# The tail of a two-layer attention and expert kernel: early ranks for tiles 0 to 5, centred rows for the last tile, expert 0 behind the ids

### Which function is being tuned?

```python
x = x + xattn0(layernorm(x), ctx)     # 8 heads of 64; out = a*softmax(q2 k1')v1 + (1-a)*softmax(q1 k2')v2, then @ Wout
x = x + ffn0(layernorm(x))            # top-1 gate over 8 experts with one shared We; rows past CAP0 of an expert get 0
x = x + xattn1(layernorm(x), ctx)     # 8 heads of 64
x = x + ffn1(layernorm(x))

def route(tokens, router_w):          # T = 1024, E = 8, capacity 160
    probs = softmax(tokens @ router_w.T)
    top1_idx, top1_prob = argmax(probs), max(probs)
    order = lexsort((-top1_prob, top1_idx))          # by expert, then by falling probability
    keep = position_in_expert < capacity
    return where(keep, top1_idx, 0)                  # rows that do not fit go to expert 0
def ffn1(tokens):
    e = route(tokens, router_w)
    return relu(tokens @ W1[e] + b1[e]) @ W2[e] + b2[e]
```

### What was edited?

Tiles 0 to 5 form the first group of the ranking, and tiles 6 and 7 are each ranked by themselves, as a row of comparisons against all earlier ones and a column of the earlier ones against them (`later_row`). Tile 7's h_2 is only centred; its reciprocal root is multiplied into the row minimum and into the scale of the exponential, and tile 7's router row comes from a centred, turned copy, with the root multiplied into the logits. The normed row that is stored and used by expert 0 is made afterwards. Logits of tiles 6 and 7 are read in PSUM by VectorE. The copies of `prob_row` go from VectorE to ScalarE. `out0` of tiles 4 and 5 comes after the ids on TensorE, and the `pick_id` products come last before the ids on VectorE. GpSimd makes half of the `b20_x` tiles later, `keep_awake` before the gathers goes from 12 to 5, and 7 are put between the halves of the last attention.

```diff
 # VectorE, in the last step
+                if not nxt:
+                    prob_less(0, G0)
                 if b:
                     divide(0, dl_exp, dl_rec, dl_w, nB, 1.0)
...
+                if not nxt:
+                    centred(h_b[:, :], x1[:, :], mv_b, b_mv, b_h, nA)
                 if b:
                     divide(1, dl_exp, dl_rec, dl_w, nB, 1.0)
 # VectorE, tail
+            def later_row(t):
+                V.tensor_tensor(ahead[:, 0:t, t * P:(t + 1) * P], prob_row[:, t * P:(t + 1) * P].unsqueeze(1).broadcast_to([P, t, P]),
+                                r_prob[:, 0:t].unsqueeze(2).broadcast_to([P, t, P]), ALU.is_le).then_inc(ahead_s, 1)
...
-            normed(h_2[:, :], x2[:, :], mv_2, rstd_2, b2_rstd, b2_h, NT)
+            centred(h_2[:, :], x2[:, :], mv_2, b2_mv, b2_h, NT)
+            choices(1, 0, G0)
...
             ranks_before(0)
             ranks_before(1)
             ranks_before(2)
+            dve.wait_ge(b2_rstd, both(NT) + 1)
+            for par in range(2):
+                dve.wait_ge(dl_mm, NT)
+                V.tensor_reduce(low_last[:, par, :], chunks(s_bank[par]), AX.X, ALU.min).then_inc(low_last_s, 1)
+                dve.wait_ge(low_last_s, par + 1)
+                V.tensor_scalar(low[:, par, :], low_last[:, par, :], rstd_2[:, 1:2], None, ALU.mult).then_inc(dl_low, 1)
...
+            before_earlier(3)
+            divide(0, dl_exp, dl_rec, dl_w, NT, 1.0)
+            normed(rows_all[:, NT - 2, 0:D], rows_all[:, NT - 2, D:2 * D], mv_c, rstd_c, c_rstd, c_h, NT - 1)
+            before_later(3)
+            divide(1, dl_exp, dl_rec, dl_w, NT, 1.0)
...
             stats(rows_all[:, NT - 1, D:2 * D], stat_c, mv_c, c_mv, NT)
-            ranks_before(3)
-            normed(rows_all[:, NT - 1, 0:D], rows_all[:, NT - 1, D:2 * D], mv_c, rstd_c, c_rstd, c_h, NT)
-            ranks_before(4)
-            probabilities(2, NT - 1, NT, rank=5)
-            choices(2, NT - 1, NT, rank=5)
-            ranks_before(6)
-
+            centred(h_c[:, :], rows_all[:, NT - 1, D:2 * D], mv_c, c_mv, c_h, NT)
             dve.wait_ge(row_sb, 3)
             dve.wait_ge(f_prob, 2)
-            V.tensor_scalar(ahead[:, NT - 1, :], prob_row[:, :], r_prob[:, NT - 1:NT], None, ALU.is_lt)
+            before_earlier(G0)
+            tied(G0)
+
+            dve.wait_ge(cl_mm, NT)
+            done(V.tensor_reduce(r_max[:, NT - 1:NT], t_odd[:, 0:E], AX.X, ALU.max))
+            dve.wait_ge(c_rstd, both(NT))
+            V.tensor_scalar(r_less[:, NT - 1, :], t_odd[:, 0:E], r_max[:, NT - 1:NT], rstd_c[:, 1:2], ALU.subtract,
+                            ALU.mult).then_inc(f_less, 1)
+            normed(rows_all[:, NT - 1, 0:D], rows_all[:, NT - 1, D:2 * D], mv_c, rstd_c, c_rstd, h_all_s, NT)
+            prob_sum(3, NT - 1, NT)
+            choice_marks(3, NT - 1, NT)
+            choice_picks(NT - 1, NT)
+            later_row(G0)
+            dve.wait_ge(f_prob, 3)
+            V.tensor_scalar(ahead[:, NT - 1, 0:T - P], prob_row[:, 0:T - P], r_prob[:, NT - 1:NT], None, ALU.is_lt)
+            dve.wait_ge(row_sb, 4)
+            V.tensor_scalar(ahead[:, NT - 1, T - P:T], prob_row[:, T - P:T], r_prob[:, NT - 1:NT], None, ALU.is_lt)
             tied(NT - 1)
-            V.tensor_tensor(ahead[:, 0:NT - 1, T - P:T], prob_row[:, T - P:T].unsqueeze(1).broadcast_to([P, NT - 1, P]),
-                            r_prob[:, 0:NT - 1].unsqueeze(2).broadcast_to([P, NT - 1, P]), ALU.is_le).then_inc(ahead_s, 1)
+            later_row(NT - 1)
+            pick_ids(1, 0, G0)
+            pick_ids(2, G0, NT - 1)
+            pick_ids(3, NT - 1, NT)
 # TensorE, between the scores of the last tile and the ids (after)
+            ranks_of_tile(0)
+            ranks_of_tile(1)
+            ranks_of_tile(2)
+            keep_awake(m0, 4)
+            turn_half(0, dl_w, dl_tmm, NT)
...
+            keep_awake(m0, 3)
+            turn_half(1, dl_w, dl_tmm, NT)
...
+            pe.wait_ge(ob_sb, NT)
+            pe.wait_ge(hid0_sb, 5)
+            join_heads(m0, att_bt, wo, x3_mm)
+            hidden0(6)
+            pe.wait_ge(row_sb, 3)
+            hidden0(7)
+            ranks_of_tile(3)
+            both_copied(dl_tsb, NT)
+            pe.wait_ge(c_h, NT)
+            turn(t_even[:, 0:P], h_c[:, :], ident[:, :]).then_inc(ct_mm, 1)
+            ranks_of_tile(4)
+            ranks_of_tile(5)
+            pe.wait_ge(ct_sb, NT)
+            mm(t_odd[:, 0:E], h_ct[:, :], rw_t[:, :], start=True, stop=True).then_inc(cl_mm, 1)
...
+            ranks_of_later(G0)
+            out0(2, s_even)
+            pe.wait_ge(f_pick, 3)
+            ranks_of_later(NT - 1).then_inc(rank_mm, 1)
             pe.wait_ge(hid0_sb, 12)
-            out0(5, s_odd)
+            out0(3, s_even, y0_mm)
...
             last.then_inc(idx_mm, 1)
+            out0(4, s_odd)
+            out0(5, s_odd)
             out0(6, s_odd)
             out0(NT - 1, s_odd, y0_mm)
-            keep_awake(t_even, 12)
+            keep_awake(t_even, 5)
 # ScalarE
-                                                bias=low[:, par, c:c + 1], scale=-1.0, accum_out=wsum[:, par, c:c + 1])
+                                                bias=low[:, par, c:c + 1], scale=by, accum_out=wsum[:, par, c:c + 1])
```

More of the change, by code:

```diff
@@ L429, in _ @@
             pool.wait_ge(x3_all_s, NT - 2)
-            for t in range(NT - 1):
+            for t in range(4):
                 nc.gpsimd.tensor_tensor(b20_x[:, t, :], rows_all[:, t, D:2 * D], b20_b[:, :], ALU.add).then_inc(b20_x_s, 1)
@@ L433, in _ @@
             pool.wait_ge(x3_s, NT)
-            nc.gpsimd.tensor_tensor(b20_x[:, NT - 1, :], rows_all[:, NT - 1, D:2 * D], b20_b[:, :], ALU.add).then_inc(b20_x_s, 1)
+            for t in range(4, NT):
+                nc.gpsimd.tensor_tensor(b20_x[:, t, :], rows_all[:, t, D:2 * D], b20_b[:, :], ALU.add).then_inc(b20_x_s, 1)
             pool.wait_ge(rows_stored, 16 * NT)
@@ L549, in hidden0, with token_exp @@
                                      bias=b1_t[:, c:c + 1]).then_inc(hid0_sb, 1)
+            def token_exp(r, t0, t1):
+                act.wait_ge(f_less, r)
+                nc.scalar.activation(r_exp[:, t0:t1, :], r_less[:, t0:t1, :], ACT.Exp).then_inc(f_exp, 1)
+            token_exp(1, 0, G0)
             turned(0, dl_tmm, dl_tsb, NT - 1)
@@ L559, in _ @@
             hidden0(2)
[L560 to L566, removed]
+            for c in range(0, C, 2):
+                act.wait_ge(ql_mm, NT)
+                nc.scalar.activation(ql[:, c:c + 2, :], chunks(m0)[:, c:c + 2, :], ACT.Copy, scale=-SCALE).then_inc(ql_sb, 1)
+            exp_half(0, dl_low, dl_tmm, NT - 1, dl_exp, NT, minus_r2[:, :])
+            exp_half(1, dl_low, dl_tmm, NT - 1, dl_exp, NT, minus_r2[:, :])
+            turned(0, dl_tmm, dl_tsb, NT)
+            out_of_psum(ht_all[:, (NT - 2) * P:(NT - 1) * P], m1[:, P:2 * P], ct_mm, ct_sb, NT - 1)
             hidden0(3)
-            turned(0, dl_tmm, dl_tsb, NT)
+            turned(1, dl_tmm, dl_tsb, NT)
+            token_exp(2, G0, NT - 1)
             hidden0(4)
-            turned(1, dl_tmm, dl_tsb, NT)
+            out_of_psum(att_bt[:, :, :], chunks(o_b), ob_mm, ob_sb, NT)
+            out_of_psum(prob_row[:, G0 * P:(NT - 1) * P], m1[:, 0:P], row_mm, row_sb, 3)
             hidden0(5)
             hidden0(6)
-            out_of_psum(att_bt[:, :, :], chunks(o_b), ob_mm, ob_sb, NT)
             hidden0(7)
[L575 to L580, removed]
+            out_of_psum(h_ct[:, :], t_even[:, 0:P], ct_mm, ct_sb, NT)
+            token_exp(3, NT - 1, NT)
+            out_of_psum(ht_all[:, (NT - 1) * P:T], t_even[:, 0:P], ct_mm, ct_sb, NT + 1)
+            out_of_psum(prob_row[:, (NT - 1) * P:T], t_even[:, 0:P], row_mm, row_sb, 4)
             for u in range(8, 12):
@@ L721, in gate_result, with per_tile, per_expert, done @@
                 stats(x2[:, :], stat_2, mv_2, b2_mv, n)
+            def per_tile(w, t0, t1):
+                return w[:, t0:t1].unsqueeze(2).broadcast_to([P, t1 - t0, E])
+            def per_expert(w, t0, t1):
+                return w[:, :].unsqueeze(1).broadcast_to([P, t1 - t0, E])
+            chain = [0]
+            def done(ins, meanwhile=None, t=None):
+                chain[0] += 1
+                ins.then_inc(f_dve, 1)
+                if t is not None:
+                    meanwhile(t)
+                dve.wait_ge(f_dve, chain[0])
+            def prob_less(t0, t1):
+                dve.wait_ge(cl_s, t1)
+                done(V.tensor_reduce(r_max[:, t0:t1], lg_all[:, t0:t1, :], AX.X, ALU.max))
+                V.tensor_tensor(r_less[:, t0:t1, :], lg_all[:, t0:t1, :], per_tile(r_max, t0, t1), ALU.subtract).then_inc(f_less, 1)
             def step(k, b, c, nxt):
@@ L792, in _, with prob_sum @@
             step(NT - 1, True, True, False)
[L795 to L818, removed]
+            def prob_sum(r, t0, t1):
                 dve.wait_ge(f_exp, r)
@@ L821, in probabilities, with choice_marks, choice_picks, choices @@
```

(172 more changed lines are left out.)

41 lines of the change are left out of this document (18 added, 23 removed).

### Where does the old version spend its time?

One profiled execution on the slowest core, in us unless ns is written; L12 is line 12 of the kernel. 1 busy time (PEld: TensorE's weight loads), 2 busy tenths in 40 slices (PEclk: granted clock), 3 DMA queues, 4 the chain that ended last, 5 costly groups with the idle time before them and its releaser, 6 DMA issues.

```text
span 242.0 us, 5975 instructions
## 1 busy us (share of the span) xinstructions
PE 220.6 (91%) x1994; PEld 178.7 (74%) x1994; DVE 171.6 (71%) x521; ACT 141.9 (59%) x573; POOL 75.7 (31%) x171
## 2 busy tenths in 40 slices
PE   5878979999999999999999999999787998999990
PEld 1755956977987897798789779878655587759980
DVE  1288578789888978988897898889564789603340
ACT  2157187767667776766777676677853743015630
POOL 3200133024421602442160244214028020175463
PEclk9999999999999999999999999999998899999998
DMA  4990030030003002000300200000000000163000
GB/s 124 356 283 3 0 114 0 0 90 23 24 1 108 0 22 89 20 22 0 108 0 22 90 18 22 0 4 0 24 0 22 1 4 22 42 145 100 17 31 27
DMA packets 14096, 11.97 MB, mean 49 GB/s; under 512 B 1461, under 2 KB 11496, under 8 KB 14080
## 3 DMA queue, kind: packets, MB, share of 16 engines
q1 hardware_dynamic: 12960, 9.97, 13.3%
q0 software_dynamic: 752, 1.64, 2.5%
q10 hardware_dynamic: 368, 0.16, 0.2%
HBM read 9.73 MB, written 2.15 MB: 49 GB/s over the span
## 4 chain that ended last, share of the span: by engine, by line
PE 59%; DVE 19%; issue 7%; DMA 6%; ACT 5%; POOL 3%; DVEq 0%; POOLq 0%; ACTq 0%
PE m L955 15%; PE s_even L967 7%; PE o_a L991 6%; PE m L1002 4%; PE t_odd L973 4%; PE t_even L973 3%; ACT probs L479 3%; PE m L959 3%; PE t_even L1356 3%; DVE probs L653 3%; DMA alpha<-_L_xattn_alpha_attn_dram 2%; DVE low L641 2%; DMA xg<-rows_dram,g_idx 2%; DVE k L634 2%; PE m L1346 1%
## 5 line engine op out<-in xcount | busy, mean ns | idle before, releaser
L479 ACT ACTIVATE probs<-s_even,low 128x128 f32<-128x128 f32 x96 | 34.2, 377 | 9.9 <-DVE low L641 9.9
L479 ACT ACTIVATE probs<-s_odd,low 128x128 f32<-128x128 f32 x96 | 34.7, 401 | 0.0
L955 PE MATMUL m<-xc_t,wk 128*128 128x128 f32 x192 | 27.1, 284 | 1.5 <-DVE q L735 1.2
L955 PEld LDWEIGHTS m<-xc_t,wk 128*128 128x128 f32 x192 | 23.2, 191 | 5.3 <-issue 3.5
L653 DVE SCALAR_TENSOR_TENSOR probs<-probs,alpha,rsum 128x512 f32<-128x512 f32 x32 | 24.4, 761 | 1.1
L959 PE MATMUL m<-wv,xc_t 128*128 128x512 f32 x48 | 24.6, 594 | 0.0
L479 ACT ACTIVATION_READ_ACCUMULATOR probs<-s_odd,low 128x1 f32 x96 | 23.0, 240 | 0.0
L479 ACT ACTIVATION_READ_ACCUMULATOR probs<-s_even,low 128x1 f32 x96 | 20.6, 214 | 0.0
L967 PE MATMUL s_even<-k,q 64*128 64x128 f32 x128 | 18.4, 284 | 2.1 <-ACT probs L479 1.5
L967 PEld LDWEIGHTS s_even<-k,q 64*128 64x128 f32 x128 | 15.4, 187 | 5.2 <-issue 3.4
L967 PE MATMUL s_odd<-k,q 64*128 64x128 f32 x128 | 18.5, 285 | 0.0
(11 more groups left out here) (263 smaller groups left out, 548.2 us busy)
## 6 DMA issues: line engine op xcount, KB each, us to landing
w<-in_L_ffn_W_dram SPq DMA_DIRECT2D x16, 256.0 KB, 3.0
rows_dram<-rows_all SPq DMA_DIRECT2D x8, 128.0 KB, 1.7
wq<-in_L_xattn_Wq_dram SPq DMA_DIRECT2D x3, 256.0 KB, 5.3
wk<-in_L_xattn_Wk_dram SPq DMA_DIRECT2D x3, 256.0 KB, 6.0
wv<-in_L_xattn_Wv_dram SPq DMA_DIRECT2D x3, 256.0 KB, 6.1
x_in<-in_x_dram SPq DMA_DIRECT2D x8, 64.0 KB, 1.9
out_dram<-acc SPq DMA_DIRECT2D x2, 256.0 KB, 2.4
ctx_in<-in_ctx_dram SPq DMA_DIRECT2D x7, 64.0 KB, 1.9
```

The costliest lines, as they stand in the source:

```text
L479: last = nc.scalar.activation(probs[:, par, c, :], chunks(s_bank[par])[:, c, :], ACT.Exp, bias=low[:, par, c:c + 1], scale=-1.0, accum_out ...
L955: last = mm(chunks(bank)[:, c, :], w[:, c * P:(c + 1) * P], src, start=True, stop=True)
```

### How fast was the old version?

| | value |
|---|---|
| median of 3 runs | 244.79 us (244.41 to 246.54) |
| profiled execution, its own time | 243.75 us |
| span of the trace | 242.0 us |
| busy share PE / DVE / ACT / POOL | 91% / 71% / 59% / 31% |
| granted TensorE clock, mean | 0.989 of full |
| chain that ended last | PE 59%, DVE 19%, issue 7%, DMA 6%, ACT 5%, POOL 3% |

### What did the forecast say?

The last tile's serial chain from second norm to ids, gathers and experts was taken as the bound. 2.2 - 0.7 = 1.5 us, plus 0.1 to 0.2 us from out0, gave ids about 1.6 us earlier: 243.1 us, range 241.5 to 244.8 us.

### Did it help?

The kernel now needs 1.4% less time.

The kernel takes 241.17 us (median of 4 runs, 240.78 to 241.91) against 244.73 us before: ratio 0.9858, interval 0.9814 to 0.9902, or 3.56 us less.

The account below looks back on a forecast made before the run.

Parts of the forecast that it names:

- VectorE longer behind the maximum by 0.7 us: From the router's maximum to the ids: two column operations instead of one and six small ones cost about 0.7 us more.
- x3 about 1.0 us earlier: Last tile's second attention: minimum over the scores about 1.7 us earlier, part lost to ranks and scalings, x3 near 196.4 us.
- h_2 centred instead of normed: Last tile's second norm: VectorE, with statistics at 181.07 us, need not wait until 182.00 us for two GpSimd operations.
- x3 to the router's maximum in 2.7 us instead of 3.9: Last tile's router row: without the GpSimd pair and the logits' copy, the maximum comes near 199.1 us.
- out0 of tile 5 between the ranks and the ids, worth 0.1 to 0.2 us: TensorE ahead of the ids: moving this piece into the gathers' wait gains little, as VectorE's at_rank needs most of it.
- The gathers follow the ids, and four out0 fit in the wait: Behind the ids: gathers move with them, and four out0 tiles take 4.4 us, 1.1 us each, within the wait.
- The way to the other side: TensorE's waits lower its clock, or out0 or the accumulator's later store delays gathered tiles: 246.0 us; over 1% slower 0.07.

### Why was the prediction too careful?

The kernel is 3.56 us faster where 1.7 us were forecast. The traces of the two kernels, measured from the last tile's x1 to the end, have 3.48 us: 1.49 us up to x3, 1.36 us from x3 to the router's maximum, 0.11 us from there to the ids, 0.49 us from the ids to the second gathered tile, and nothing behind it. That this is so near to 3.56 us is in part chance: x1 itself came 0.38 us later after the change, and the two profiled executions took 243.75 and 240.78 us, 2.97 us apart.

**The main cause** is that the last tile's serial chain ahead of the ids, which VectorE and TensorE run together, became 2.96 us shorter, where 1.6 us were forecast. Three parts of the change were undone alone in the kernel after. With the router row taken from the normed row again, the kernel took 243.6 us instead of 241.17 us, and the router's maximum came 1.36 us later. With the comparisons of tiles 5 and 6 back behind the router row it took 243.18 us, the ids 1.58 us later. With out0 of tiles 4 and 5 back ahead of the ids it took 243.28 us, the ids 1.00 us later. The fourth part is TensorE's clock during the scores: kept up in the kernel before, it brought x3 forward by 1.02 us. The effects can't be added up: the three undone parts alone come to 4.9 us at the ids (the first moved them by 2.29 us), since each makes the other engine wait, and the change also adds work on VectorE.

Against the forecast, the ids gained 0.49 us more up to x3, 0.16 us more from x3 to the maximum, and 0.71 us more behind it, and 0.49 us came behind the ids, which no term had.

**The step that failed: VectorE longer behind the maximum by 0.7 us.** This is the largest error, and its sign is wrong too. From the maximum to the start of the last column of comparisons it was 4.01 us before and is 3.76 us after, and up to the ids, with the small products for them, it is 0.11 us less. The sum counted the second column and the small products, and left out what had gone from this stretch: the comparisons of tiles 5 and 6, which stood in it and now run in VectorE's waits for x3 and for the router row. Put back, they delay the ids by 1.58 us. Up to the last column alone they cost 1.69 us (5.45 instead of 3.76 us), so what was added there must be about 1.69 - 0.25 = 1.4 us, an estimate: twice the 0.7 us counted, and still less than what went.

**x3 about 1.0 us earlier: right in direction, 0.5 us too small.** Measured from x1 it is 1.49 us. The forecast had the minimum over the scores 1.7 us earlier and 0.7 us of that lost again; measured from x1 the minimum is 2.83 us earlier and 1.34 us is lost again. The step left out the clock. Before, TensorE's clock was granted 0.50 between 186 and 189 us, in the scores; in the 9 us ahead of the fall no wait of its matmuls was longer than 0.4 us. With four unread matmuls put into those waits of the kernel before, and nothing else changed, the clock stayed at 1.00 and x3 came 1.02 us earlier. After the change the clock is 1.00 there as well; no run shows which part of the change does that. The Trainium skill, "TensorE: Matmul & The Clock Gate", Part 1, has a clock of 1.2 or 2.4 GHz by how busy the engine has lately been; the trace agrees on the two levels, with 0.50 and 1.00 granted. Fewer waits are not the whole story: the kernel after has a wait of 1.17 us behind the scores, longer than any of those, and keeps 1.00.

What the prediction named first, h_2 centred instead of normed, is the small part: the kernel after with h_2 normed again took 241.8 us, and its x3 was only 0.27 us later although the minimum was 0.80 us later, since without the two scalings 0.53 us is saved ahead of the exponentials. The two figures for the clock and for h_2 come from different kernels, so the 0.2 us left over are not assigned.

**x3 to the router's maximum in 2.7 us instead of 3.9: right.** It is 2.51 us. With only the router row taken from the normed row again it was 3.87 us, exactly the value of before.

**out0 of tile 5 between the ranks and the ids, worth 0.1 to 0.2 us: the price was right, but nothing was gained there, and the other piece was not counted.** After the change out0 of tile 3 stands in the same place, and from VectorE's first operation on the ranks to the ids it is 2.48 us in both kernels. A second out0 put into this place in the kernel after costs 0.11 us. What counts is out0 of tile 4 ahead of the ranks, for which the sum had no term: put back, it delays that first operation by 0.89 us. This holds only with VectorE freed. In the kernel before, with the same two out0 moved behind the ids and fewer unread matmuls after them, the ids did not move (0.09 us later) and the kernel took 246.03 us, a ratio of 1.0022 with an interval that includes 1: VectorE was the limit.

**The gathers follow the ids, and four out0 fit in the wait: nearly.** The four took 3.84 us and held up nothing that the trace shows. The second gathered tile came 0.49 us sooner after the ids. TensorE waited 0.41 us for it before and does not wait after. Before, it was there 4.25 us after the issue of its gather, and in the kernel after it was used after 3.89 us. A rival cause is the store of the accumulator's second half, which before began just as this gather was issued; it did so too in the kernel after with the two out0 put back ahead of the ids, where the tile took 4.38 us. But with h_2 normed again the tile was used only after 4.24 us, although that store could not begin until 1.8 us after the issue; the longest of its nine gathers took 4.2 us to land, against 3.7 us in the kernel after. So the store is not needed for such a delay, no run separated it from the rest, and the cause stays open.

**The way to the other side.** The prediction feared that TensorE's waits would lower its clock or that out0 would delay the gathered tiles. Neither happened in the kernel after. A fall of the clock behind waits of the tail is in the traces of three variants. In the one with the router row normed TensorE had waited 1.38 us, the clock was then 0.54 to 0.60 for some 4 us, and the ids lost 0.93 us beyond the maximum's 1.36 us; that the clock is the cause of these 0.93 us is read from the trace and not tested.

**What the clock does to the 3.56 us.** The kernel before is also measured at a lower mean clock than the kernel after: nearly all of its executions had 0.969 to 0.990, those of the kernel after 0.984 to 0.995. Three executions of the kernel before at 0.997 took 242.9 to 243.9 us, two of the kernel after at 0.995 took 240.8 and 240.9 us. These few are about 2.6 us apart, so an estimated 1 us of the 3.56 us goes with the clock, as much as x3 gained in the run with the four unread matmuls.

### What carries over to other kernels?

Where two engines reach a point within a few tenths of a microsecond of each other, price a change on both together: moving two out0 pieces was worth nothing with VectorE late and 1.0 us with VectorE freed. When counting VectorE's new work in a stretch, list what left it too; work that needs only earlier tiles belongs in the waits of the last one. When an operation leaves a place on the chain, look at what the new order puts there. And for each removed or added wait of TensorE, read the granted clock of the next few microseconds, and of several executions: here a lower clock went with 2.29 instead of 1.36 us for one step, and in another run it gave back half of a gain of 1 us.

### What did the runs show of the hardware?

- Four unread matmuls (12 of them in a row took 2.75 us) in TensorE's waits kept the granted clock at 1.00 through the scores, where it had been 0.50 for about 3 us, and x3 came 1.02 us sooner. In the same run the clock fell to 0.50 at 210 to 212 us, behind the same waits of 0.24 and 0.55 us ahead of the ids through which it had stayed at 1.00 in the kernel before.
- The length of one wait does not tell whether the clock falls. Behind a wait of 1.38 us (199.15 to 200.53 us) it was still 1.00 up to 202 us and 0.54 in the 2 us after. Behind waits of 1.17 us (kernel after) and 1.69 us (kernel after with two out0 ahead of the ids) it stayed at 1.00, and in the kernel before it fell with no wait over 0.4 us in the 9 us ahead.
- Nearly the same code had TensorE at 0.50 for some 3 us between 19 and 25 us in five traces and at 1.00 in three.
